# Int8 attention: keys and rounded weights made in the second mixture's last expert and return of rows, values beside the rounding

**Profile.** How to read it: one execution, slowest core, us unless ns; L and a number is a source line. 1 busy time by engine, 2 the same in 40 slices (tenths; PEclk the granted TensorE clock), 3 DMA queues, 4 the chain that set the end, 5 groups by cost and what they waited for, 6 DMA issues and landing times. The chain is left out here.

```text
span 2185.0 us, 28195 instructions
## 1 busy us (share of the span) xinstructions
PE 1890.5 (87%) x9865; PEld 1087.4 (50%) x9892; DVE 1180.5 (54%) x2301; ACT 965.6 (44%) x2063; POOL 649.2 (30%) x700
## 2 busy tenths in 40 slices
PE   4987678989968998999999999999799999558976
PEld 1432336745423763675357743577444666323443
DVE  6747326925437775873756627566210131376847
ACT  3664125514238655553536634366221221133766
POOL 6315108402508241341612213122130070253101
PEclk9998888988989999999999999999998999677998
DMA  8720411020010000101000000000204331236200
GB/s 152 139 83 1 147 50 35 11 113 38 0 39 1 1 1 1 58 1 58 1 1 1 1 1 0 1 1 1 99 31 163 122 131 51 66 116 167 67 1 20
DMA packets 46296, 107.79 MB, mean 49 GB/s; under 512 B 9628, under 2 KB 28841, under 8 KB 40998
## 3 DMA queue, kind: packets, MB, share of 16 engines
q1 hardware_dynamic: 43084, 97.11, 15.0%
q0 software_dynamic: 3072, 8.87, 1.3%
HBM read 75.30 MB, written 21.07 MB: 44 GB/s over the span
## 5 line engine op out<-in xcount | busy, mean ns | idle before, releaser
L2711 PEld LDWEIGHTS bank<-qa_cross_probs_t,qa_vx 128*128 128x128 f32 x1024 | 123.9, 191 | 84.9 <-ACT qa_cross_probs_t L2447 84.9
L2439 ACT ACTIVATE qa_cross_probs<-bank,qa_cross_neg_max 128x512 f32<-128x512 f32 x128 | 88.2, 689 | 155.7 <-DVE qa_cross_neg_max L2408 155.5
L2711 PE MATMUL bank<-qa_cross_probs_t,qa_vx 128*128 128x128 f32 x1024 | 145.6, 285 | 4.8 <-ACT qa_cross_probs_t L2447 4.8
L2408 DVE TENSOR_REDUCE qa_cross_neg_max<-bank 128x1 f32<-128x512 f32 x128 | 88.5, 692 | 96.2 <-PE bank L2705 92.6
L2705 PE MATMUL bank<-qa_kx,qa_qx 128*128 128x512 f32 x256 | 130.5, 594 | 3.5 <-PEq L49 3.5
L2525 POOL TENSOR_TENSOR qa_cross_shifted<-qa_cross_low,qa_cross_grid 128x512 f32<-128x512 bf16 x32 | 37.0, 1156 | 256.5 <-DVE qa_cross_grid L2518 256.5
L397 DVE TENSOR_REDUCE ca_neg_max<-bank 128x2 f32<-128x1024 f32 x64 | 77.6, 1222 | 30.0 <-PE bank L321 29.9
L2026 ACT ACTIVATE f_hid<-bank,f_b 128x320 f32<-128x320 f32 x64 | 33.7, 527 | 131.5 <-PE bank L1976 131.5
L397 DVE TENSOR_REDUCE ia_neg_max<-bank 128x2 f32<-128x1024 f32 x64 | 77.4, 1221 | 25.4 <-PE bank L321 25.3
L1987 PE MATMUL bank<-f_w,f_hid 128*128 128x256 f32 (+1 forms) x384 | 88.9, 384 | 0.5 <-ACT f_hid L2026 0.5
L2439 ACT ACTIVATE qa_self_probs<-bank,qa_self_neg_max 128x256 f32<-128x256 f32 x128 | 59.5, 470 | 56.2 <-DVE qa_self_neg_max L2408 56.2
(11 more groups left out here) (561 smaller groups left out, 4461.7 us busy)
## 6 DMA issues: line engine op xcount, KB each, us to landing
f_w<-in_f_w SPq DMA_DIRECT2D x21, 1024.0 KB, 7.5
ca_k<-ca_k_parts SPq DMA_DIRECT2D x48, 128.0 KB, 5.2
ia_k<-k_scratch SPq DMA_DIRECT2D x8, 768.0 KB, 6.0
f_w<-in_f_w SPq DMA_DIRECT2D x1, 3840.0 KB, 18.2
ca_q<-ca_q_parts SPq DMA_DIRECT2D x48, 64.0 KB, 5.2
key_windows<-la_rows SPq DMA_DIRECT2D x12, 256.0 KB, 3.7
k_scratch<-ia_k_parts SPq DMA_DIRECT2D x4, 768.0 KB, 3.7
ia_q<-q_scratch SPq DMA_DIRECT2D x8, 384.0 KB, 6.8
```

The costliest lines, as they stand in the source:

```text
L2408: nc.vector.tensor_reduce(neg_max[:, i % 4, :], score_bank(i)[:].rearrange("p (s w) -> p s w", w=W), AX.X, ALU.max, negate=True).then_inc( ...
L2439: nc.scalar.activation(probs[:, i % 3, cols], score_bank(i)[:, cols], ACT.Exp, bias=neg_max[:, i % 4, s:s + 1], accum_out=sums[:, i % 4, s ...
L2711: last = nc.tensor.matmul(bank[:, kk * P:(kk + 1) * P], vx[:, b * KC + c, h // 2 * HD:(h // 2 + 1) * HD], probs_t[:, c, :], start=(c == 0) ...
```

**Timings so far.**

| | before |
|---|---|
| time, median of 3 runs (lowest, highest) | 2187.19 us (2184.78, 2190.11) |
| the profiled execution: its own time, and its span | 2186.69 us, 2185.0 us |
| busy over the span: PE, DVE, ACT, POOL | 87%, 54%, 44%, 30% |
| granted TensorE clock, mean | 0.938 |
| `PE` digits of slices 33 to 38 of 40 (54.6 us each) | 9 9 5 5 8 9 |
| splitting the keys on POOL, L482 and L486, x8 each | 15.0 us and 11.4 us |
| splitting the queries on POOL, L482 and L486, x4 each | 4.6 us and 4.6 us |
| values on PE, L2885, x64 | 14.1 us |

**Computes.**

```python
# the third layer's mixture: 8 experts, 2 per token, capacity 160 rows per choice, and a shared expert
h = gelu(einsum('ecd,edf->ecf', buf, w1) + b1); y = einsum('ecf,efd->ecd', h, w2) + b2 + low_rank
out = sum_k y[e_k, pos_k] * w_k + 0.2 * shared;   x = x + out
# the fourth layer's attention, 16 heads of 16
def qdq(x): s = max(max|x|, axis=-1) / 127; return clip(round(x / s), -127, 127) * s
xn = layernorm(x)
q = qdq(xn) @ qdq(wq).T + bq              # only tokens and the weights wq, wp are rounded
k, v = split(ctx @ wkv.T + bkv)           # keys and values depend on the context and the weights alone
x = x + qdq(softmax(q k^T / 4) v) @ qdq(wp).T + bp
```

**Change tried.** A new object, `Int8Early`, carries the attention's work that does not depend on x into the mixture. Its loads are issued with the last expert's weights; VectorE rounds `wq` and `wp` ahead of the last expert's down products; after these TensorE turns the two weights and makes four keys, and then one key after the sum of each of the first four tiles; ScalarE adds the bias; the three-way split is shared by ScalarE and VectorE (it was ScalarE and GpSimd), one step of it ahead of the weighing of each returned tile. The mixture's block now ends with the stores of the keys landed. In the attention, GpSimd fills only the ones columns of the value tile, in the layer norm, where the keys are also loaded; eight of sixteen value tiles are made beside the rounding of the tokens; and queries, their split, their stores and first loads, the other values and the bias on x share one stage. Cut to its core:

```diff
 def gelu_mixture(nc, g, ternary, early):
+        plan += [("weight", E_N, j) for j in range(2)] + [("key", E_N, i) for i in range(DC * B)]
+        KEYS_FIRST = 4
             def _(sp):
+                    if e == E_N - 1:
+                        sp.wait_ge(ternary.bias_steps, ternary.BIAS_STEPS)
+                        early.load(sp)
                 send_back(sp, E_N - 1)
+                early.store_keys(sp)
             def _(pe):
+                for j in range(2):
+                    early.turn_weight(pe, j, bank(item)).then_inc(made, 1)
+                for i in range(KEYS_FIRST):
+                    key(i)
                 for t in range(NT):
                     pe.wait_ge(weighed, 2 * t + 2)
...
                     last.then_inc(summed, 1)
+                    if KEYS_FIRST + t < DC * B:
+                        key(KEYS_FIRST + t)
             def _(act):
+                    elif kind == "key":
+                        early.add_bias(k, bank(item)).then_inc(act_read, 1)
+                        act.wait_ge(*is_read(item))
+                        early.splitter.scalar_step(act, k)
+                early.splitter.scalar_step(act, DC * B)
             def _(dve):
+                    if item == ("down", E_N - 2, SC - 1):
+                        early.round_weights(dve)
+                split = lambda i: early.splitter.subtract_step(dve, nc.vector, i)
+                split(0)
+                split(1)
                 for t in range(NT):
+                    if t + 2 <= DC * B:
+                        split(t + 2)
                     dve.wait_ge(returned[t], 32)
 def int8_attention(nc, g, ternary, early):
-            layer_norm(nc, g, "ln_a3", g.x, g.xn, loads=[(wq[:], g.dram["ia_wq"]), ...])
+            layer_norm(nc, g, "ln_a3", g.x, g.xn, loads=[(wv_t[:], g.dram["ia_wv"]), (v_bias[:], g.dram["ia_v_bias"])],
+                       beside=clear_values, more=load_keys)
             to_tokens(nc, g, mem, "ia_tok", g.xn, tokens, DC)
             with nc.Block() as block:
-                # SP stores keys, PE makes keys, ACT and POOL split them
+                # PE makes values 0 to 7, ACT copies them
                 def _(dve):
                     int8_round_trip(nc, steps, tokens[:], NT, D, stat)
-                    int8_round_trip(nc, steps, wq[:], DC, D, stat)
-                    int8_round_trip(nc, steps, wp[:], DC, D, stat)
-                    steps.do(nc.vector.memset(v[:], 1.0))
-                    # and the bias on x
             to_features(nc, g, mem, "ia_feat", tokens, g.xn, NT, DC)
-            to_features(nc, g, mem, "ia_wqt", wq, wq_t, DC, DC)
-            to_features(nc, g, mem, "ia_wpt", wp, wp_t, DC, DC)
-            stream(nc, pmem, "ia_q", DC * NH, multiply, evacuate, g.bank, act_share=0)
-            stream(nc, amem, "ia_vals", B * KC, multiply, evacuate, g.bank, act_share=0, beside=QueriesOut())
+            with nc.Block() as block:
+                def _(sp):
+                    for b in range(B):
+                        sp.wait_ge(q_splitter.third, b + 1)
+                        heads.store_q(sp, b, lambda r: q_parts[:, r, b])
+                        if b == 1:
+                            heads.wait_stored(sp, 0)
+                            for half in range(2):
+                                heads.load_queries(sp, half)
+                # PE: four query products, then values 8 to 15; ACT and POOL split the queries;
+                # DVE: queries from PSUM, bias on all values, bias on x
         class Prelude:
             def sync(self, sp):
-                for half in range(4):
-                    heads.load(sp, half)
+                heads.wait_stored(sp, 1)
+                for half in range(2, 4):
+                    heads.load_queries(sp, half)
+class Int8Early:
+    def store_keys(self, sp):
+        for b in range(B):
+            sp.wait_ge(self.splitter.third, DC * (b + 1))
+            self.heads.store_k(sp, b, lambda r: self.k_parts[:, r, b])
+        for b in range(B):
+            sp.wait_ge(self.heads.stored[b], 16 * STORES)
```

More of the change, by code:

```diff
@@ L255, in load, with load_keys, load_queries, load_rows @@
     def load(self, sp, half):
-        b, first = half // 2, half % 2 * EIGHT
[L258 to L262, removed]
+        if half % 2 == 0:
+            self.wait_stored(sp, half // 2)
+        self.load_keys(sp, half)
+        self.load_queries(sp, half)
+    def load_keys(self, sp, half):
+        self.load_rows(sp, half, self.k, self.g.k_scratch)
+    def load_queries(self, sp, half):
+        self.load_rows(sp, half, self.q, self.g.q_scratch)
+    def load_rows(self, sp, half, tile, scratch):
+        b, first = half // 2, half % 2 * EIGHT
+        src = scratch[b].rearrange("r (c h s) -> (r c) h s", c=HR, h=H)[:, first:first + EIGHT, :]
+        sp.dma_start(tile[0:ROWS6, b % 2, first:first + EIGHT, :], src).then_inc(self.half_in[half], 16)
 def turned_attention(nc, g, mem, name, heads, values, finish, added=None, first=None, loads_after=None):
@@ L1755, with gelu_mixture @@
 EXPERT_ROWS = E_N * SLOTS
-def gelu_mixture(nc, g, ternary):
+def gelu_mixture(nc, g, ternary, early):
     F = 1024
@@ L1877, in gelu_mixture @@
         ternary.work_in(mem)
+        free = [w[:, 1].rearrange("p c f -> p (c f)") for w in (w1, w2)]
+        keys = [free[i // 4][:, i % 4 * HALF:(i % 4 + 1) * HALF] for i in range(DC * B)]
+        early.work_in(mem, ternary, keys, arrived[:].rearrange("p e c d -> p (e c d)").rearrange("p (s h) -> p s h", h=HALF))
         w_in = [mem.sem("f2_w_in0"), mem.sem("f2_w_in1")]
@@ L1902, in on_act @@
             kind, _, k = item
-            return kind == "up" or kind == "turn" and k % 2 == 1
+            return kind in ("up", "weight", "key") or kind == "turn" and k % 2 == 1
         def is_read(item):
@@ L2006, in _, with key @@
                     down(e)
+                def key(i):
+                    item = ("key", E_N, i)
+                    bank_free(item)
+                    early.make_key(pe, i, bank(item)).then_inc(made, 1)
+                for j in range(2):
+                    item = ("weight", E_N, j)
+                    bank_free(item)
+                    early.turn_weight(pe, j, bank(item)).then_inc(made, 1)
+                for i in range(KEYS_FIRST):
+                    key(i)
                 for t in range(NT):
@@ L2023, in _ @@
                         nc.scalar.copy(gathered[:, k, :], bank(item)[:, 0:SLOTS]).then_inc(act_read, 1)
+                    elif kind == "weight":
+                        early.copy_weight(k, bank(item)).then_inc(act_read, 1)
+                    elif kind == "key":
+                        early.add_bias(k, bank(item)).then_inc(act_read, 1)
+                        act.wait_ge(*is_read(item))
+                        if k == 0:
+                            act.wait_ge(ternary.steps_done, ternary.STEPS_OF_SUM + ternary.PIECES * ternary.PASSES)
+                        early.splitter.scalar_step(act, k)
                     else:
@@ L2761, in int8_round_trip, with int8_attention @@
     steps.do(v.tensor_tensor(x, x, wide(0), ALU.mult))
-def int8_attention(nc, g, ternary):
+def int8_attention(nc, g, ternary, early):
     HD = 16
+    V_FIRST, V_ALL = 8, B * KC
     with ExitStack() as stack:
@@ L2773, in int8_attention @@
         stat = mem.sbuf("ia_stat", [P, 2, NT])
-        bias = mem.sbuf("ia_bias", [P, 3 * DC])
         v_bias = mem.sbuf("ia_v_bias", [P, D])
-        wp_t = mem.sbuf("ia_wp_t", [P, DC, D])
+        bias, heads = early.bias, early.heads
         attention = stack.enter_context(ExitStack())
         amem = Memory(nc, attention)
-        v = amem.sbuf("ia_v", [P, B * KC, H, VN])
+        v = amem.sbuf("ia_v", [P, V_ALL, H, VN])
         norm = amem.sbuf("ia_norm", [P, QT, GROUP])
-        heads = Heads(nc, g, amem, "ia")
+        q_parts = amem.sbuf("ia_q_parts", [P, 3, B, DC * S], BF16)
+        heads.allocate(amem)
         with ExitStack() as prep:
@@ L2793, in int8_attention @@
-            wv_t = pmem.sbuf("ia_wv_t", [P, DC, D])
[L2794 to L2797, removed]
+            wv_t = pmem.sbuf("ia_wv_t", [P, DC, D])
+            v_cleared = pmem.sem("ia_v_cleared")
+            v_heads = lambda i, n: v[:, i:i + n, :, 0:HD]
@@ L2798, in int8_attention, with clear_values, load_keys @@
+            heads_of = lambda ap: ap.rearrange("p (h c) -> p h c", c=HD)
+            def clear_values(pool):
+                nc.gpsimd.memset(v[:, :, :, HD:], 1.0).then_inc(v_cleared, 1)
+            def load_keys(sp):
+                for half in range(4):
+                    heads.load_keys(sp, half)
+            layer_norm(nc, g, "ln_a3", g.x, g.xn, loads=[(wv_t[:], g.dram["ia_wv"]), (v_bias[:], g.dram["ia_v_bias"])],
+                       beside=clear_values, more=load_keys)
             to_tokens(nc, g, mem, "ia_tok", g.xn, tokens, DC)
@@ L2799, in int8_attention @@
             rounded = mem.sem("ia_rounded")
[L2800 to L2814, removed]
```

(139 more changed lines are left out.)

7 lines of the change are left out of this document (removed).

**Effect.** Run time went down by 1.8%.

| | before | after |
|---|---|---|
| time, median (lowest, highest) | 2186.51 us (2184.78, 2190.11) | 2148.17 us (2145.52, 2149.40) |
| ratio to before, 95% interval | | 0.9818 (0.9806 to 0.9830) |
| profiled execution: its own time, its span | 2186.69 us, 2185.0 us | 2145.52 us, 2143.7 us |
| busy: PE, DVE, ACT, POOL | 87%, 54%, 44%, 30% | 88%, 55%, 45%, 29% |
| granted TensorE clock, mean | 0.938 | 0.949 |

The account below looks back on a forecast made before the run. The prediction took VectorE, not the keys, to bound the key stage, with TensorE mostly waiting. Its terms, 24.4 + 2.7 + 2 + 13 - 4 = 38 us less, gave about 2149, taken as 2150 us, range 2142 to 2163.

Parts of the forecast that it names:

- 24.4 us leave the stage and GpSimd's absence gives another 2: Token-rounding stage: weights' rounding, value-tile filling and bias on x leave, 24.4 us; GpSimd no longer beside token rounding, 2 us.
- the rounding fits into VectorE's idle time ahead of the last down products: Last expert in the mixture: the weights' rounding was claimed to fit VectorE's idle time before the last down products.
- the weight transposes give 2.7 us: After the rounding stage: the weight transposes, 1951.5 to 1954.2 us, were claimed to go, saving 2.7 us.
- the first score would come about 20 us after the first query product, 13 us sooner: Merged query stage: query products, seven values, bias on x; first score at about 20 us instead of 32.8, 13 less.
- the last stores were to be issued by about 18.5 us after the first product: End of the merged query stage: the query split's last stores were claimed issued by about 18.5 us.
- 6 plus 10: Merged query stage: the split starts after the second product, about 6 us in, and takes about 10 us on GpSimd.
- the return of rows costs 3 to 4 us more: Return of rows: weighing behind split steps on VectorE, steps of about 3 us instead of 2.5, 3 to 4 us more.
- The chances: Whole kernel: faster was given 0.95, same 0.02, slower 0.03.

**Why the prediction was right, and where three of its steps were not.**

The forecast was 2150 us, 38 us less; measured are 2148.17 us and 38.3 less. The main cause is VectorE's work in the stage that rounds the tokens, which set that stage's end: 36.82 us before, 10.44 after, 26.4 of the 38. By the trace before, these were 13.6 us of rounding two weights, 8.7 of filling the value tile and the wait ahead of it, 1.6 of bias on x, and 2.5 by which the tokens' own rounding was slower beside GpSimd.

The stage could become that short only because the keys left it as well. In the trace before, their split on GpSimd ended at 1939.6 us and their last store was issued by 1941.9, while VectorE ended at 1946.6. Without VectorE's later work, but with the keys, it would have lasted some 31.5 us by these rows, an estimate that no run tests.

- That 24.4 us leave the stage and GpSimd's absence gives another 2: right, 26.4 by the traces. With the weights' rounding put back alone the stage was 7.0 us longer, and the kernel took 2163.54 us, some 10 us more than the changed kernel when each is set against the kernel before that ran beside it (ratios 0.9864 and 0.9818). With GpSimd subtracting beside it, the stage was 10 us longer still and the kernel took 2172.33 us. So the weights' 13.6 us were about half their own work and half GpSimd's. The filling, the bias and the keys were not put back alone; the shares of filling and bias are read from the trace before.
- That the rounding fits into VectorE's idle time ahead of the last down products: right. There it takes 7 us, and the next copy still waits 6.98 us for TensorE.
- That the weight transposes give 2.7 us: too small, 4.2. The token transposes became faster too, 3.43 to 1.94 us, because the short stage leaves TensorE's granted clock at 1.00 (it averaged 0.74). With the weights put back TensorE stood idle for 10.3 us, the clock over the transposes was 0.50, and they took 3.65 us; with TensorE kept busy in that gap they took 1.94 again, though the kernel as a whole was no faster for it (2163.74 us).
- That the first score would come about 20 us after the first query product, 13 us sooner: mis-sized, it came after 21.95, 10.85 sooner. The step that failed is the end of the merged stage, in which the queries, their split, their stores and the other values run together: the last stores were to be issued by about 18.5 us after the first product. They were out at 20.7. The split itself ended at 16.2, as forecast (6 plus 10). The mis-sized term is the issuing of the stores behind it: 2.5 us were allowed, 4.5 passed. SP holds the first query loads ahead of the last six stores and issues these from 1940.04 to 1945.08 us, while GpSimd is done at 1940.6 and VectorE at 1941.8. With the merge and the early loads undone this stretch took 30.6 us and the kernel 2160.51 us; by the traces the two are worth 8.7 us.
- That the return of rows costs 3 to 4 us more: right in size, 3.6, wrong in its cause. The prediction let the split steps on VectorE pace the weighing to the end. They do so for seven tiles; the last then waits 2.12 us for its gathered rows, which land in 4.0 us in the median instead of 2.8 beside the key stores. With those stores left out the add on x came 2.1 us sooner, counted from the last copy of the down products, and the seventh weighing did not move.

The errors cancel: the query stage gave 2.2 us less than forecast and the transposes 1.5 more, and of two changes that were not in the sum the layer norm took 1.35 us more and the turn of the tokens to rows 1.66 less. Both of these are TensorE's clock: the granted clock averaged 0.81 instead of 0.89 in the layer norm, whose first eight products took 6.41 us instead of 5.07, and 1.00 instead of 0.62 in the turn, whose 16 transposes took 1.94 instead of 3.60. In the five runs of the experiments the same products took 5.34 to 6.36 us and the same transposes 2.38 to 3.37, and the two together 8.7 us each time, as before the change. So the clock comes up sooner or later from run to run, and that the forecast came within 2 us is in part luck.

The chances fit less well than the time does. If faster is to mean 2% or more, the measured 1.8% counts as the same, to which the prediction gave 0.02, and its own 2150 us, 1.7% less, lay short of 2% too. That there is a gain is clear: the interval of the ratio ends at 0.9830.

The Trainium skill, "SBUF — State Buffer", section "SBUF: two separate sides", says that VectorE and GpSimd lock a shared pair of ports against each other for whole instructions, and that VectorE needs it in a two-port mode or with two SBUF inputs. The runs agree: beside GpSimd's subtractions the one-input pass over 128x512 went from 0.43 to 1.37 us, the two-input one from 0.69 to 1.63, and the reduction stayed at 0.69.

**What to carry to other kernels.**

Sum the engine that ends a stage, not the work the stage is named for, and then the one that would end it next: here a stage that seemed to be about keys was ended by VectorE, but the keys' last store was issued only 5 us earlier, so both had to leave. Look for idle time of the same engine elsewhere: the rounding of the weights, moved ahead of the down products, delayed nothing there. Before costing a moved VectorE pass, look at what GpSimd did beside it: its duration in the new place can be a third of the old one. After merging stages, count the issuing queue as an engine as well: here the stores and loads that SP issued in order ended the stage, 3.3 us behind VectorE.

**What the hardware showed that was not expected.**

- Ending VectorE's stage early also sped TensorE. The same 16 transposes took 3.65 us at a granted clock of 0.50 (1.2 GHz, after 10.3 us of idling) and 1.94 us at 1.00 (2.4 GHz); the 16 query products 9.35 and 7.1 us.
- The slowing between VectorE and GpSimd goes both ways: 14 subtractions of 128x512 took 1.74 us each in the mean on GpSimd beside the rounding (24.4 us busy), against 1.16 for one of the same size in the query stage.
- Stores that SP issues slow gathers that GpSimd issues: the gathered rows landed in 4.0 us in the median beside the key stores, in 2.9 with these left out and in 2.8 before the change. The return moved 266 GB/s in the changed kernel and 90 before. The Trainium skill, "DMA: Bandwidth & Descriptors", section "Queues, rings and completion order", says that each DMA engine takes turns between the queues it has work for, packet by packet; the longer landings agree with it.
